# Layernorm powers in seven batches, statistics dealt out anew, and x loads ahead of the expert weights

### What is the reference?

```python
def ffn(x, Wg, bg, We, be):                    # x is layernormed
    probs = softmax(x @ Wg + bg)               # 256 gate outputs
    idx = argmax(probs)
    p = probs[idx]
    e = idx % 8                                # one of 8 experts
    return relu(x @ We[e] + be[e]) * p

x = x + 0.5 * ffn(layernorm(x), ...)
x = x + attention(layernorm(x), ...)           # causal, 16 heads, rotary part shared by the heads
x = x + 0.5 * ffn(layernorm(x), ...)
```

### Which lines change?

The six batches become seven: groups 4 to 11 were two batches of four and are now batches of two, three and three. The statistics of group 6 are taken one iteration of the loop earlier (at group 0), and those of group 15 too (at group 8); of the others the iteration stays. The powers and offsets of the batches from the fourth on are taken at groups 1, 3, 6 and 9, where they were at 1, 5 and 9. In f1 the second load of x goes ahead of the gate weights, and the loads of groups 8 to 11 ahead of the expert weights; the write of the padding goes behind the loads of x. The last part of the diff changes the order of f2's issues only in the padding write.

```diff
@@ -59,10 +59,10 @@
     SHORT = 4
     N = tokens // P + E - 1
 
-    BATCHES = ((0, 1), (1, 2), (2, 4), (4, 8), (8, 12), (12, 16))
+    BATCHES = ((0, 1), (1, 2), (2, 4), (4, 6), (6, 9), (9, 12), (12, 16))
     assert BATCHES[-1][1] == NG_
-    STATS_AT = {0: (5,), 1: (6, 7), 2: (8,), 3: (9,), 4: (10,), 5: (11,), 6: (12,), 7: (13,), 8: (14,), 9: (15,)}
-    SHIFT_AT = {1: 3, 5: 4, 9: 5}
+    STATS_AT = {0: (5, 6), 1: (7,), 2: (8,), 3: (9,), 4: (10,), 5: (11,), 6: (12,), 7: (13,), 8: (14, 15)}
+    SHIFT_AT = {1: 3, 3: 4, 6: 5, 9: 6}
     XL = 8
     ctx = ExitStack()
     with ctx:
@@ -196,24 +196,25 @@
                 def load_x(n):
                     sp.dma_start(rows[:, n, :, 0:D], xv[n]).then_inc(x_loaded[n % XL], 16)
 
-                load_x(0)
+                for n in range(2):
+                    load_x(n)
                 if weights:
                     sp.dma_start(wg[:], weights["Wg"].rearrange("(c p) f -> p c f", p=P)).then_inc(w_loaded, 16)
-                load_x(1)
+                load_x(2)
                 if weights:
                     sp.dma_start(bgb[:], weights["bg"].partition_broadcast(P)).then_inc(bg_loaded, 16)
-                for n in range(2, XL):
+                for n in range(3, XL):
                     load_x(n)
-                if weights:
-                    for c in range(DC):
-                        sp.dma_start(we[:, c, :].rearrange("p (e f) -> p e f", e=E),
-                                     weights["We"][:, c * P:(c + 1) * P, :].rearrange("e p f -> p e f")).then_inc(we_loaded, 16)
-                    sp.dma_start(beb[:], weights["be"].rearrange("e f -> (e f)").partition_broadcast(P)).then_inc(we_loaded, 16)
-                sp.wait_ge(made, 3)
-                sp.dma_start(routed[spare:spare + P, :], padding[:]).then_inc(padded, 16)
                 for n in range(XL, NG_):
                     sp.wait_ge(ln_stats, n - XL + 1)
                     load_x(n)
+                    if weights and n == XL + 3:
+                        for c in range(DC):
+                            sp.dma_start(we[:, c, :].rearrange("p (e f) -> p e f", e=E),
+                                         weights["We"][:, c * P:(c + 1) * P, :].rearrange("e p f -> p e f")).then_inc(we_loaded, 16)
+                        sp.dma_start(beb[:], weights["be"].rearrange("e f -> (e f)").partition_broadcast(P)).then_inc(we_loaded, 16)
+                sp.wait_ge(made, 3)
+                sp.dma_start(routed[spare:spare + P, :], padding[:]).then_inc(padded, 16)
                 if load_next:
                     load_next(sp)
                 pad(sp, range(0, E, 2))
```

### What does the profiler show before the change?

The page is one execution under the profiler, slowest core; times in us unless marked ns, Lnnn a source line. Parts: engine busy times, 40 slices in busy tenths (PEclk is TensorE's granted clock), DMA queues, the critical chain, the costliest instruction groups (busy, mean ns, idle before and its releaser), DMA issues. The chain is left out here.

```text
span 1410.1 us, 27864 instructions
## 1 busy us (share of the span) xinstructions
PE 1208.4 (86%) x7802; PEld 746.9 (53%) x7802; DVE 1052.5 (75%) x4314; ACT 764.0 (54%) x1698; POOL 698.0 (50%) x1115
## 2 busy tenths in 40 slices
PE   5674897379999999999999999999999964774994
PEld 4563675225555555555555555555555534663773
DVE  5776797258887887887887887888887716874895
ACT  4674565115555555555565565565565525782663
POOL 2666577233543543543543544544544313664775
PEclk9887899579999999999999999999999997997998
DMA  9423564075556556556556556556645317224562
GB/s 309 135 85 126 165 197 148 31 184 154 139 135 164 150 137 162 154 136 159 156 136 177 139 136 157 159 136 154 163 121 154 81 46 250 85 81 148 171 199 95
DMA packets 150663, 204.92 MB, mean 145 GB/s; under 512 B 19737, under 2 KB 125616, under 8 KB 150384
## 3 DMA queue, kind: packets, MB, share of 16 engines
q1 hardware_dynamic: 119312, 116.31, 27.0%
q0 software_dynamic: 28320, 84.18, 23.8%
q10 hardware_dynamic: 2880, 2.66, 0.7%
HBM read 82.70 MB, written 71.86 MB: 110 GB/s over the span
## 5 line engine op out<-in xcount | busy, mean ns | idle before, releaser
L1209 ACT ACTIVATE at_probs<-bank 128x512 f32<-128x512 f32 (+1 forms) x768 | 389.6, 526 | 349.8 <-PE bank L1326 349.2
L1041 DVE CUSTOM_DVE_ANT_0 at_masked<-bank,at_causal 128x128 bf16<-128x128 f32 (+3 forms) x1024 | 460.8, 482 | 101.0 <-PE bank L1310 97.4
L929 POOL TENSOR_SCALAR_AFFINE_SELECT at_probs<-at_probs 128x256 f32<-128x256 f32 x512 | 202.5, 420 | 435.7 <-ACT at_probs L1209 434.2
L1324 PE MATMUL bank<-at_qs,at_ks_hi 97*128 97x512 f16 (+3 forms) x1024 | 309.4, 302 | 6.0 <-ACT at_probs L1209 2.5
L1326 PE MATMUL bank<-at_qs,at_ks_lo 96*128 96x512 f16 (+3 forms) x1024 | 281.2, 300 | 0.0
L1310 PE MATMUL bank<-at_ks_hi,at_qs 96*128 96x128 f16 (+3 forms) x1024 | 265.2, 301 | 6.3 <-DVE at_nmax L1041 5.2
L604 PE MATMUL bank<-ffn_we,f_sxT 128*128 x568 | 156.9, 400 | 10.3 <-issue 7.1
L1324 PEld LDWEIGHTS bank<-at_qs,at_ks_hi 97*128 97x128 f16 x1024 | 99.0, 97 | 114.9 <-issue 48.8
L1340 PE MATMUL bank<-at_probs,at_v 128*32 128x512 f32 (+3 forms) x2048 | 152.6, 439 | 2.4 <-POOL at_probs L929 1.4
L1326 PEld LDWEIGHTS bank<-at_qs,at_ks_lo 96*128 96x128 f16 x1024 | 100.7, 98 | 93.8 <-issue 47.6
L251 POOL DMA_INDIRECT routed<-f_rows,f_row_i x128 | 123.9, 968 | 51.6 <-issue 32.4
(11 more groups left out here) (128 smaller groups left out, 1907.4 us busy)
## 6 DMA issues: line engine op xcount, KB each, us to landing
f_srow<-routed SPq DMA_DIRECT2D x130, 130.0 KB, 2.4
at_qs<-at_rot_q POOLq DMA_DIRECT2D x64, 256.0 KB, 3.2
at_ks_hi<-at_rot_k_hi POOLq DMA_DIRECT2D x64, 256.0 KB, 4.5
at_ks_lo<-at_rot_k_lo POOLq DMA_DIRECT2D x64, 256.0 KB, 5.3
f_rows<-in_x SPq DMA_DIRECT2D x16, 512.0 KB, 9.4
at_x<-x SPq DMA_DIRECT2D x16, 512.0 KB, 4.8
scratch_k_hi<-at_k_hi SPq DMA_DIRECT2D x32, 256.0 KB, 3.3
scratch_k_lo<-at_k_lo SPq DMA_DIRECT2D x32, 256.0 KB, 3.3
```

The source lines that it names most:

```text
L929: nc.gpsimd.affine_select(out=tiles, in_=tiles, compare_op=ALU.is_ge, fill=0.0, base=0, pattern=[[0, 2], [1, P]], channel_multiplier=-1).t ...
L1041: last = nc.vector.tensor_tensor_reduce(masked[:, (p - (p > 2)) % 2, at:at + n], bank[:, at:at + n], causal[:, T - n:T], 1.0, MASKED, ALU. ...
L1209: nc.scalar.activation(probs[:, g % 2, hq, at:at + n], SC[(s + j) % 2][:, 0:n], ACT.Exp, scale=SCALE).then_inc(probs_ready, 1)
L1324: nc.tensor.matmul(bank[:, at:at + n], ks_hi[:, slot, keys], qs[:, slot, kt * P:T], start=True, stop=False)
```

### What were the times without the change?

| | |
|---|---|
| time, median of 3 runs | 1418.41 us (1414.36 to 1423.06) |
| the profiled execution | 1412.12 us, its span 1410.1 us |
| busy share of the span | PE 86%, DVE 75%, ACT 54%, POOL 50% |
| first row indices known (the end of the work of the first group) | 35.25 us in f1, 1190.75 us in f2 |
| starts of two scatters (L251) that follow each other without a wait | 1.26 us apart |
| start of the last scatter of the half | 136.72 us in f1, 1290.73 us in f2 |
| DVE waiting for POOL's power (L372 on L245) in f2's sorting half | 12.7 us in 4 waits |

### Faster or slower?

Run time went down by 1.1%.

The changed kernel takes 1402.72 us (median of 4 runs, 1402.13 to 1403.92), the kernel before in the same comparison 1419.38 us (1414.36 to 1423.06): ratio 0.9893, 95% interval 0.987 to 0.9917. The forecast was 1398 us, between 1390 and 1410.

What follows compares the result with a forecast made beforehand. The prediction took GpSimd's scatters and powers to bound both sorting halves once border waits mostly went. Savings of 10.6 + 12 - 2 = 20.6 us from 1418.4 gave 1398 us, 8 times in 10 between 1390 and 1410.

Steps and rivals of the forecast that it cites:

- Batch borders cost the kernel before 3.5 us of VectorE each: Sorting halves: VectorE waits 3.50 us for the power; 4.9 us lost a border, three borders a phase, 14.6 us.
- The power then runs behind VectorE's work: Batch borders: statistics complete an iteration or more early, so the power overlaps VectorE and most of 14.6 us goes.
- 2 us taken off for powers that come late: GpSimd queue: powers late behind scatters were expected to take 2 us off the gain.
- GpSimd as the new limit: Sorting halves, from first known rows: 64 scatters at 1.26 us, 80.6 us, plus powers with additions, 9.7 us, bound them.
- its 12 us: First phase's sorting half: last scatter was to end at 125.6 instead of 137.7 us, saving 12 us.
- its 10.6: Second phase's sorting half: GpSimd was to end near 1281 instead of 1291.7 us, saving 10.6 us.
- No gain from loading x earlier: Start of first phase: nothing given, as the first gate waits for third-group statistics, whose load stays behind gate weights.
- The way to the other side: Powers queued behind scatters stall VectorE at four borders, 4.9 us more each phase: 1428 us; slower by over 1%: 0.03.

### Why was the prediction nearly right in the time, and where steps failed?

**The main cause.** The change makes the kernel 16.7 us faster (ratio 0.9893), first of all because VectorE stands less at the borders between batches of powers: three waits of 3.5 us, 10.5 us in each feed-forward phase, became 1.4, 1.4 and 3.2 us, 5.9 to 6.0 us. That is 9.1 of the 14.6 us by which the two sorting halves became shorter in the traces. The second phase's half is 4.3 us shorter, with 4.5 us less of these waits. In the first phase, which is 10.3 us shorter, the first rows (the row indices of the first group) are also known 4.2 us earlier, and VectorE's waits for gate results behind the borders fell from 5.5 to 3.4 us. With the batches and the deal of the statistics alone the kernel took 1401.96 us, the same as the changed kernel's 1402.72; with the new order of loads alone it took 1419.50 us against 1419.13 before; with the batches and the loads but the old deal 1404.91 us.

**Batch borders cost the kernel before 3.5 us of VectorE each, 4.9 us with what follows: right for the kernel before, but what follows stayed.** What follows is VectorE's second wait, for a gate result of TensorE: in the second phase 3.9 us at three borders before, and 3.5 us at two of the three after. So the half shrank by what the first waits shrank, and not by 4.9 us for 3.5. Where the second wait came, behind the border at 1198.70 us, a first wait of 1.38 us cost 3.0 us: three groups take 19.8 us from one row index to the next (1196.38 to 1216.17), and 16.8 us (1190.19 to 1207.01) in the kernel whose powers stand further ahead in GpSimd's queue. Where it did not, behind the one at 1218.49 us, the same first wait cost 1.7 us (1216.17 to 1235.91 against 1207.01 to 1225.03).

**"The power then runs behind VectorE's work", with 2 us taken off for powers that come late: this step failed by its size.** The statistics were complete an iteration ahead, as said. But GpSimd's queue is in program order, and there the power stood behind the four scatters of the group before, 5 us of work that itself can start only when that group's rows are known. At 1195.99 us the power's addition starts without any wait, right behind a scatter that ended at 1195.95, and VectorE waits 1.38 us for the result. At the last border the power has sixteen columns (2.95 us) and VectorE's iteration no statistics in it, and the wait is 3.20 us. With the three powers moved ahead of three of the four scatters, nothing else changed, all three waits are gone, both halves are 5.5 us shorter and the kernel takes 1394.38 us. So late powers cost 11 us by the halves and 8.3 us in time, not 2.

**GpSimd as the new limit, 80.6 us of scatters and 9.7 us of powers from the first known rows to the end of the last scatter: the sum was right and its place wrong.** With the powers moved ahead that stretch takes 90.5 us in both phases, where the forecast had 90.3, and GpSimd waits for no rows after the second group. In the changed kernel it takes 96.3 and 97.5 us, and GpSimd idles 10.0 us of the second one for row indices. VectorE waits for the power behind the scatters, and GpSimd then for the rows that VectorE brings late. The limit that the forecast counted is the floor of this order of work; in the changed kernel GpSimd sets the pace only for the last six groups.

The last scatter of the changed kernel's second sorting half holds GpSimd for 0.96 us, and in the chain of waits its transfer takes 2.48 us. The Trainium skill, "Perfetto Trace Analysis", section "DMA Instruction — SWDGE (GPSIMD)", says that the window the profiler gives such a DMA ends when the descriptors are generated, not when the data has moved. This case's trace agrees. Scatters that wait for nothing start 1.26 us apart, less than such a transfer takes, so what one cost the queue behind it was here 1.26 us, 0.96 us of it busy.

**What made up for it in the sum, by luck.** By stages the forecast was 22.6 us for the two halves ahead of the 2 us, and 14.6 were measured. The first half gained 10.3 of its 12 us, the second 4.3 of its 10.6. From the first known rows on, the two halves took 13.2 us more than the forecast's sum; but the first rows were known 25.2 us after the first statistics instead of 29.4 in the first phase, and 22.8 instead of 23.7 in the second, 5.0 us that the forecast had at nothing. Of the first phase's 4.2 us, 2.6 are the third group's statistics, which started 5.0 us after the first instead of 7.6, and 1.6 are the statistics of group 5, taken while VectorE used to wait 2.36 us for the first gate result: from that result to the first rows it is 10.1 us in the changed kernel and with the batches and the deal alone, and 11.7 us in all three kernels with the old deal. The medians also lie 16.7 us apart, 2.1 more than the halves of the one pair of traces, for which no run here gives a cause. Without these two the gain, worked out from these numbers, would have been some 9.6 us where the forecast had 20.6.

**No gain from loading x earlier: right in the time, wrong in its reason.** The reason given was that the third group's load keeps its place behind the gate weights. It does, but it moved ahead of the gate's bias, and that group's statistics start at 9.94 to 11.09 us in the four kernels with the new order, and at 12.67 and 13.47 us in the two with the old one. With the loads alone the first half was 4.6 us shorter in the trace, the time the same (1.0003, 0.9981 to 1.0025). On top of the new batches the loads take 1.2 us off the first half (121.7 to 120.5) and nothing off the time. Why the earlier start doesn't reach the time is open.

**The way to the other side** that was named, VectorE waiting at four borders as long as it had at three, did happen in part: waits behind the scatters' queue are real, but there are three of them and they are shorter.

### What carries over to other kernels?

When work is batched so that its inputs are ready earlier, look at where its instruction stands in its own engine's queue: a producer with short idle gaps can still deliver late, because what is ahead of it there is waiting for something else. A row without idle time before it, followed by another engine's wait for it, is the sign; moving the instruction ahead of work that nobody waits for yet gave 8.3 us more here. A floor counted from one engine's total work holds only if that engine never waits, so the count needs the order of the two queues beside it. And a shorter wait doesn't save what comes behind it: here a second wait followed two of three first ones, and in all kept nearly its length.

### What did the runs show that was not expected?

The power costs less per column the more it takes: 1.05 us for 4 columns, 1.67 for 8, 2.32 for 12 and 2.95 for 16. So the new cut adds little: two powers of sixteen took 5.90 us, one of eight and two of twelve take 6.31.

TensorE's clock fell behind two of the three borders of the changed kernel's second phase. Behind the one at 1198.70 us the gate products of the next group take 5.17 us where the others take 3.62, and the granted clock is 0.72 of full speed from 1201.9 to 1208.0 us, a mix of the two levels 1.2 and 2.4 GHz, after a stretch in which TensorE was busy 2.35 of 5.4 us. Behind the one at 1239.28 us they take 5.31 us. Behind the one at 1218.49 us they take 3.62 us at the full clock, after a stretch just as idle (2.24 of 5.3 us). Before, such a group took 4.2 to 4.3 us behind all three borders: the shorter waits of VectorE did not spare TensorE its slow groups. VectorE's second wait came behind the same borders as the slow gate products. In the profiled execution the second phase lost another 1.2 us to such a group at its start (4.50 us from 1183.03), which the kernel with the batches and the deal alone did not.

The stages that no kernel here touches differ by microseconds between executions: from f1's last scatter to f2's first statistics 1030.4 us in the profiled execution of before, 1034.7 in that of the changed kernel and 1036.7 with the loads alone. The attention alone, from f1's last write to f2's first statistics, took 918.7 to 924.3 us in the six kernels. A gain of 2 to 4 us seen in a trace is not yet one in the time.
